# Attention stage of an eight-core graph kernel: another order on every engine, early loads in pieces

### Which function is being tuned?

```python
# x (16, 1024, 256), adj (16, 1024, 1024), float32
def layer0(h, adj, W, a1, a2, g1, b1, g2, b2, g3, b3):
    Wh = jnp.einsum('bnf,of->bno', h, W)
    ei, ej = Wh @ a1, Wh @ a2
    att = ei[:, :, None] + ej[:, None, :]
    att = _bn(att, g1, b1)                  # batch norm over graphs and columns
    att = jnp.where(att >= 0, att, 0.2 * att)
    att = _bn(att, g2, b2)
    att = jax.nn.softmax(att, axis=2)
    att = att * adj
    h_prime = jnp.einsum('bij,bjo->bio', att, Wh)
    h_prime = _bn(h_prime, g3, b3)          # needs mean and variance over all graphs
    return jax.nn.elu(h_prime)

h = jnp.maximum(_layernorm(x), 0.0)
x = x + layer0(h, adj, ...)
# layers 1 to 3: x = x + layer(relu(layernorm(x)), adj, ...), with weights W1, W2, W, weight
```

### Which lines change?

It writes another order of calls on every engine of the attention block: `sums` and `turn_inverse` go one tile earlier among TensorE's products, GpSimd's addition of tile 6 no longer lags a graph behind, `squares` of a graph goes to the graph after, and masks, logits, norms and inverses are interleaved in another way. `spread_inverse` is called at tile 1 and not at tile 2 of the next graph. The early loads for the layers, which were issued together at two points (two whole `x` graphs and four weights at tile 48; two times seven adjacency tiles on GpSimd's queue), are issued one piece a graph: half an `x` graph in each of graphs 4 to 7, one weight in each of graphs 8 to 11, one adjacency tile in each of 14 iterations from the third on. The computation, the instructions and the bytes loaded stay what they are, but for the number of transfers.

```diff
--- before.py
+++ after.py
@@ -746,7 +746,8 @@
 def attend_block(nc, S, keep, ahead, wh_dram, e_dram, z_dram, g3b3, early, x, adj_t, weights):
     B, N, D, T, KD, OWN = S.B, S.N, S.D, S.T, S.KD, S.OWN
     PR, YR, MR, HALF = 3, 3, 4, 512
-    LAG = 3
+    LAG = 4
+    FIRST_EARLY = 4
     CENTRED = KD + 1
     TILES = B * T
     with ExitStack() as ctx:
@@ -815,6 +816,8 @@
 
             for g in range(TILES):
                 b, t = graph_tile(g)
+                if t == 1 and b >= 1:
+                    spread_inverse(b - 1)
                 if g + ADJ < TILES:
                     e.wait_ge(mask_done, g + 1)
                     load_adj(g + ADJ)
@@ -822,18 +825,19 @@
                     e.wait_ge(relu_done, g + 1)
                     e.wait_ge(e_placed, b + 1)
                     load_e(b + 2)
-                if t == 2 and b >= 1:
-                    spread_inverse(b - 1)
                 if t == 4 and 1 <= b < B - 1:
                     e.wait_ge(pv_done, b * T)
                     load_wh(b + 1)
-                if g == (OWN + 4) * T:
-                    for q in range(2):
-                        e.dma_start(early["zx"][q][:], x[q].rearrange("(t p) d -> p t d", p=P)).then_inc(early_loaded, 16)
-                    for dst, src in zip(early["weights"], weights):
-                        e.dma_start(dst, src.rearrange("(k p) o -> p k o", p=P)).then_inc(early_loaded, 16)
+                if t == 5 and FIRST_EARLY <= b < FIRST_EARLY + 4:
+                    q, h = divmod(b - FIRST_EARLY, 2)
+                    part = slice(h * T // 2, (h + 1) * T // 2)
+                    e.dma_start(early["zx"][q][:, part, :],
+                                x[q].rearrange("(t p) d -> p t d", p=P)[:, part, :]).then_inc(early_loaded, 16)
+                if t == 5 and FIRST_EARLY + 4 <= b < FIRST_EARLY + 8:
+                    n = b - FIRST_EARLY - 4
+                    e.dma_start(early["weights"][n], weights[n].rearrange("(k p) o -> p k o", p=P)).then_inc(early_loaded, 16)
             spread_inverse(B - 1)
-            e.wait_ge(early_loaded, 16 * 6)
+            e.wait_ge(early_loaded, 16 * 8)
 
         def add_prob(e, b, t):
 
@@ -852,15 +856,14 @@
                     add_prob(e, b, t)
 
             for i in range(B + LAG):
-                add(i - 3, 6)
-                if i == OWN + 8:
-                    for q in range(2):
-                        e.dma_start(early["adjt"][q][:, 0:T - 1, :],
-                                    adj_t[q].rearrange("(t p) n -> p t n", p=P)[:, 0:T - 1, :]).then_inc(early_adjt, 16)
-                add(i - 2, 1)
-                add(i - 2, 2)
-                add(i - 2, 4)
-            e.wait_ge(early_adjt, 32)
+                add(i - 1, 1)
+                add(i - 1, 2)
+                add(i - 1, 4)
+                add(i - 1, 6)
+                if 2 <= i < 2 + OWN * (T - 1):
+                    q, t = divmod(i - 2, T - 1)
+                    e.dma_start(early["adjt"][q][:, t, :], adj_t[q, t * P:(t + 1) * P, :]).then_inc(early_adjt, 16)
+            e.wait_ge(early_adjt, 16 * OWN * (T - 1))
             e.wait_ge(fin, FIN_VAR)
             e.tensor_tensor(sc3[:, 4, :], sc3[:, 3, :], keep["minus_half"][:, 0:KD], ALU.pow).then_inc(fin_pow, 1)
 
@@ -911,12 +914,16 @@
                 e.transpose(p_zt[0:T, 0:P], rinv[:], ident[:]).then_inc(rinv_turned, 1)
 
             for i in range(B + LAG):
-                turn_inverse(i - 2)
-                products(i - 2, 7)
-                for t in range(6):
-                    products(i - 1, t)
-                sums(i - 1)
-                products(i - 1, 6)
+                products(i - 1, 7)
+                products(i, 0)
+                products(i, 1)
+                products(i, 2)
+                products(i, 3)
+                products(i, 4)
+                sums(i)
+                products(i, 5)
+                turn_inverse(i)
+                products(i, 6)
 
         @block.scalar
         def _(e):
@@ -933,6 +940,7 @@
             def place_e(b):
                 if not here(b):
                     return
+                e.wait_ge(e_loaded[b % 2], (b // 2 + 1) * 16)
                 after(e, y_done, b * T)
                 e.activation(p_e[:], eb[b % 2][:], ACT.Copy).then_inc(e_placed, 1)
 
@@ -980,28 +988,28 @@
                 e.activation(u_of(b)[:, o, :], p_u[:, o, :], ACT.Copy).then_inc(u_taken, 1)
 
             for i in range(B + LAG):
+                exp(i - 2, 3)
+                take(i - 3, 0)
+                high(i - 2, 1)
+                take(i - 3, 1)
+                squares(i - 4, 0)
+                exp(i - 2, 4)
+                relu(i - 2, 6)
+                relu(i - 2, 7)
+                exp(i - 2, 5)
+                exp(i - 2, 6)
+                place_e(i - 1)
+                relu(i - 1, 0)
+                relu(i - 1, 1)
+                exp(i - 2, 7)
                 exp(i - 1, 0)
+                relu(i - 1, 2)
                 relu(i - 1, 3)
                 exp(i - 1, 1)
                 relu(i - 1, 4)
-                squares(i - 3, 1)
+                squares(i - 4, 1)
                 exp(i - 1, 2)
                 relu(i - 1, 5)
-                exp(i - 1, 3)
-                take(i - 2, 0)
-                high(i - 1, 1)
-                take(i - 2, 1)
-                exp(i - 1, 4)
-                relu(i - 1, 6)
-                relu(i - 1, 7)
-                exp(i - 1, 5)
-                exp(i - 1, 6)
-                relu(i, 0)
-                exp(i - 1, 7)
-                place_e(i)
-                relu(i, 1)
-                squares(i - 2, 0)
-                relu(i, 2)
 
         @block.vector
         def _(e):
@@ -1078,32 +1086,32 @@
                 e.tensor_scalar(minus_centre[:], centre, -1.0, None, ALU.mult).then_inc(centre_done, 1)
 
             for i in range(B + LAG):
-                mask(i - 1, 3)
+                add(i - 1, 3)
+                logits(i - 1, 5)
                 logits(i - 1, 6)
                 logits(i - 1, 7)
                 mask(i - 1, 4)
                 mask(i - 1, 5)
                 add(i - 1, 5)
-                norm(i - 2, 0)
-                mask(i - 1, 6)
                 logits(i, 0)
                 logits(i, 1)
+                norm(i - 2, 0)
                 add(i - 1, 7)
+                mask(i - 1, 6)
+                mask(i - 1, 7)
+                invert(i - 1)
+                mask(i, 0)
+                logits(i, 2)
+                inverse_rows(i - 1)
                 norm(i - 2, 1)
                 if i == 2:
                     first_centre()
-                mask(i - 1, 7)
-                logits(i, 2)
                 logits(i, 3)
-                invert(i - 1)
-                mask(i, 0)
+                logits(i, 4)
                 mask(i, 1)
-                logits(i, 4)
-                inverse_rows(i - 1)
-                logits(i, 5)
                 mask(i, 2)
+                mask(i, 3)
                 low(i, 1)
-                add(i, 3)
             e.wait_ge(norm_done, B * KD)
             e.wait_ge(square_done, (B - 1) * KD)
             n = [0]
```

### What did one profiled run look like?

The page is one execution under the profiler, slowest core; times in us unless marked ns, Lnnn a source line. Parts: engine busy times, 40 slices in busy tenths (PEclk is TensorE's granted clock), DMA queues, the critical chain, the costliest instruction groups (busy, mean ns, idle before and its releaser), DMA issues. The chain is left out here.

```text
span 1034.7 us, 15059 instructions; the slowest of 8 cores (1017.2 to 1034.7 us)
## 1 busy us (share of the span) xinstructions
PE 889.6 (86%) x5764; PEld 549.5 (53%) x5764; DVE 824.8 (80%) x1223; ACT 676.3 (65%) x798; POOL 291.7 (28%) x122
## 2 busy tenths in 40 slices
PE   2999993671799999997979999999945999999988
PEld 2799992460344444443434444444423555766777
DVE  4777747797989999978959999999748746768752
ACT  3899972784867888766858888889531433353530
POOL 1112100000443344333524444555210030332420
PEclk9999995555899999997988999999967999999989
DMA  7588634652474666587996667666321001213001
GB/s 223 146 272 269 243 135 123 209 159 89 144 209 143 226 229 211 202 252 235 226 262 224 202 204 241 223 208 222 102 63 70 14 9 41 83 41 103 2 21 61
DMA packets 59288, 163.99 MB, mean 158 GB/s; under 512 B 5072, under 2 KB 28240, under 8 KB 55120
## 3 DMA queue, kind: packets, MB, share of 16 engines
q1 hardware_dynamic: 56816, 158.83, 47.7%
q0 software_dynamic: 2400, 4.19, 2.7%
HBM read 148.13 MB, written 19.07 MB: 162 GB/s over the span
## 5 line engine op out<-in xcount | busy, mean ns | idle before, releaser
L890 PE MATMUL c_p_u<-c_masked,wh 128*128 128x512 f32 x896 | 400.7, 602 | 16.5 <-DVE c_masked L1027 13.8
L890 PEld LDWEIGHTS c_p_u<-c_masked,wh 128*128 128x128 f32 x896 | 169.5, 193 | 220.5 <-issue 203.1
L846 POOL TENSOR_TENSOR c_acc<-c_acc,c_prob 128x1024 f32<-128x1024 f32 x48 | 151.3, 3152 | 201.9 <-DVE c_acc L846 184.8
L1027 DVE TENSOR_TENSOR c_masked<-c_prob,adjr 128x1024 f32<-128x1024 f32 x128 | 191.5, 1514 | 9.6 <-issue 8.0
L947 ACT ACTIVATE c_prob<-c_y,exp_bias,bend_sign 128x1024 f32<-128x1024 f32 x128 | 157.3, 1233 | 39.1 <-DVE c_y L1014 23.9
L930 ACT ACTIVATE c_y<-eb,relu_bias,relu_scale 128x1024 f32<-128x1024 f32 x128 | 156.0, 1233 | 17.0 <-PEq L330 15.4
L1014 DVE SCALAR_TENSOR_TENSOR c_y<-c_p_e,line_scale,c_y 128x1024 f32<-128x1024 f32 x128 | 158.7, 1269 | 3.5 <-ACT c_p_e L937 2.6
L846 POOL TENSOR_TENSOR c_acc<-c_prob 128x1024 f32<-128x1024 f32 x16 | 47.3, 2958 | 96.6 <-ACT c_prob L947 96.6
L282 PE MATMUL a_pw<-a_wt_hi,a_hth 128*128 128x256 f16 x256 | 70.4, 275 | 4.7 <-DVE a_htl L185 2.5
L229 ACT ACTIVATE a_h<-a_xin,a_shift,a_rstd 128x256 f32<-128x256 f32 x128 | 66.1, 599 | 12.6 <-DVE a_shift L179 12.6
L282 PE MATMUL a_pw<-a_wt_hi,a_htl 128*128 128x256 f16 x256 | 70.5, 275 | 0.0
(11 more groups left out here) (357 smaller groups left out, 1602.6 us busy)
## 6 DMA issues: line engine op xcount, KB each, us to landing
adjr<-in_adj_t SPq DMA_DIRECT2D x128, 512.0 KB, 5.0
a_xin<-in_x SPq DMA_DIRECT2D x16, 1024.0 KB, 9.2
wh_dram<-a_wh SPq DMA_DIRECT2D x16, 1024.0 KB, 10.8
wh<-wh_dram SPq DMA_DIRECT2D x16, 1024.0 KB, 7.8
b_tb<-tau_dram SPq DMA_DIRECT2D x16, 512.0 KB, 5.0
eb<-e_dram SPq DMA_DIRECT2D x16, 512.0 KB, 6.9
c_rinv_all<-z_dram SPq DMA_DIRECT2D x16, 512.0 KB, 4.7
adjr<-in_adj SPq DMA_DIRECT2D x16, 512.0 KB, 3.6
```

The source lines that it names most:

```text
L846: e.tensor_tensor(acc[:, b % 2, :], first, prob[:, g % PR, :], ALU.add).then_inc(acc_done, 1)
L890: mm = e.matmul(p_u[:, o, half(h)], w, p, start=(t == 0 and n < 2), stop=(t == T - 1 and n >= len(terms) - 2), skip_group_check=True)
L1027: e.tensor_tensor(masked[:, g % MR, :], prob[:, g % PR, :], adjr[:, g % ADJ, :], ALU.mult).then_inc(mask_done, 1)
```

### How long did it take before?

| what | value |
|---|---|
| time, median of 3 runs | 1042.17 us (1040.53 to 1070.5) |
| profiled execution | 1036.51 us |
| its span, slowest core (core 5) | 1034.7 us |
| span of core 4, the shortest | 1017.2 us |
| PE busy (matmul) | 889.6 us, 86% |
| DVE busy | 824.8 us, 80% |
| ACT busy | 676.3 us, 65% |
| POOL busy | 291.7 us, 28% |
| first and last start of an attention product, core 5 | 261.8 and 756.4 us |
| DMA over the span | 163.99 MB, mean 158 GB/s |

### What was predicted before the run?

The prediction took TensorE and VectorE together as the bound, at 28.6 us a graph. From 1042 us it took 22 us for the early loads' stalls and 3 us for the earlier inverse, giving 1017 us, range 1000 to 1038.

### Did it help?

The kernel now needs 2.9% less time.

The change took 1008.74 us, the kernel before on the same chip 1041.35 us: ratio 0.9712, 95% interval 0.9683 to 0.9741, about 30 us faster. In a second measurement it took 1008.19 us against 1036.32 us, ratio 0.9729 (0.9704 to 0.9754). In some executions the cores of one die show a lower granted clock and the time is longer: ratios and intervals leave these out, medians keep them (without them the second measurement is 1007.3 us against 1035.4).

A forecast was written before the change was run, and what follows sets the result against it.

The forecast's parts named there:

- A graph can't take less than 28.6 us, and only losses against that come back.: Quiet stretch: TensorE and VectorE both busy 30.0 of 30 us, no instruction removed, so the floor is 28.6 us a graph.
- The bulk loads cost 22 us over three periods of the slowest core, and the pieces give nearly all of it back.: Graphs 5 to 8, where early loads are issued together: 22.3 us lost over three quiet periods, nearly all expected back.
- In pieces the loads need 230 to 245 GB/s, below the 267 of the jam.: Half to one MB beyond roughly 6 MB a graph needs 230 to 245 GB/s; transfers ran at 267 during the loss.
- The adjacency tiles and the spread inverse wait behind the bulk.: Where early loads go together, these transfers queue behind them; TensorE falls to 26.4 and VectorE to 20.9 of 30 us.
- The order gives 3 us more, because the inverse is spread earlier; some in the first graphs and some at the end.: First graphs and end: the inverse spread a tile earlier and waited for later may give some us, counted as 3.
- The way to the other side: more masks beside GpSimd's additions.: VectorE without slack: more masks beside additions could lose 3 us a graph, 48 in all, giving about 1068 us.

### Why was the prediction right, and where its sizes were off?

The prediction was 1017 us (1000 to 1038), faster by over 2% with a chance of 0.56; the change took 1008.74 us against 1041.35 us, ratio 0.9712. **Main cause:** the loads for the layers, issued together at two points (the bulk), kept the DMA engines busy (shares of 0.87 and 1.02 in two stretches of 30 us, 0.66 in a quiet one) and made the attention stage's own transfers late; issued one piece a graph they cost little. A period is the time from one graph's inversion to the next. The four periods from graph 5 to 9 took 139.8 us before and 116.5 and 114.2 us in two profiled executions of the change (means of eight cores), where four undisturbed ones take 114.1. With the pieces put into the kernel before and nothing else changed, the time fell from 1034.76 to 1012.18 us (ratio 0.9791), and in a second measurement from 1036.32 to 1017.9 us (0.9822). With the new order and the loads left together it was 1037.46 us, ratio 1.0033. The rest is the order: beside the pieces it is worth another 9.7 us.

1. *A graph can't take less than 28.6 us, and only losses against that come back.* Right for the change. In quiet a period was 28.6 us before and is 28.5 us after, with TensorE busy 30.0 of 30 us in both. Single periods of 27.9 us occur with the old order, where a longer one stands next to them.

2. *The bulk loads cost 22 us over three periods of the slowest core, and the pieces give nearly all of it back.* Right. The pieces alone gave 18 to 23 us, and the four periods went from 139.8 to 115.0 us with them (mean of eight cores). *In pieces the loads need 230 to 245 GB/s, below the 267 of the jam.* The number came out, 244 to 245 GB/s in two stretches of the kernel after, with TensorE full. The comparison was lucky: 267 GB/s is no measure of what a jam moves. With the second bulk load in flight the engines were busy throughout (share 1.02) at 221 GB/s, less than the pieces need. And in one of the two profiled executions five cores still lost 0.9 to 6.9 us between graphs 7 and 9, the worst of them behind a 9.3 us wait for the 4 KB store of an inverse; why not in the other stays open.

3. *The adjacency tiles and the spread inverse wait behind the bulk.* Right, and it has several parts. SyncE's queue stands still until the 4 KB store of the inverse has landed: 13.9 us with the bulk in flight, 3.5 us in quiet. By the Trainium skill, page "DMA: Bandwidth & Descriptors", section "Queues, rings and completion order", a transfer's completion lands only after every earlier write from the same DMA engine, across its queues; the trace agrees as far as it goes, with those 13.9 us for 4 KB. In the new order with the loads together SyncE stood for 17.0 us. With that wait moved behind three more adjacency tiles it stood for 7.0, and only 6.3 of the 31.6 us that the bulk cost there came back. The other 25.3 hold that shorter wait, the transfers that are themselves late (a tile took up to 21.8 us to land, the broadcast inverse 15 us), and TensorE's granted clock, 0.62 of full speed on average from 530 to 545 us, where TensorE stood still for 10.5 us; no run takes these apart. On GpSimd's queue the cost goes with the bytes: seven early adjacency tiles in one load (1.8 MB) cost 9.9 and 9.5 us, all fourteen at one point 18.9 us. One tile a graph, from graph 9 on, left every period at 28.5 us.

4. *The order gives 3 us more, because the inverse is spread earlier; some in the first graphs and some at the end.* This term was too small, and its reason was not the one that the traces show. Side by side the change took 1008.19 us and the old order with the same pieces 1017.9 us: 9.7 us. The first graphs were the right place. From graph 0 to 5 the slowest core of the kernel before, core 5, took 153.6 us and core 5 with the change, in the execution of the second measurement, 146.0; from 5 to 9 137.3 and 114.1; from 9 to 15 171.1 and 171.1. So 7.6 us of the order and 23.2 of the pieces make up the about 30 us of the outcome, and nothing came at the end. With the old order some cores run in periods of 30.3 us there, while others run as fast as 143.2 us for the five; with the new order all take 146.0. The means, 146.1 and 146.0 us, show nothing of this, and the time goes by the slowest core. It could be seen in the trace of before: on core 5 TensorE was busy 28.7 of 30 us from 350 to 440 us, with transfers at 208 to 210 GB/s. The new order is no help against the bulk: there the bulk cost more than in the old one, 145.7 us for four periods against 139.8. Whether the earlier inverse does that was not tried alone.

5. *The way to the other side: more masks beside GpSimd's additions.* The mechanism exists, and the order moved it the other way. The mask went from 1514 to 1406 ns on average and GpSimd's addition from 3152 to 2453 ns. Two masks beside an addition took 4.48 us, without one 2.34 us. By the Trainium skill, page "SBUF — State Buffer", section "SBUF: two separate sides", a VectorE instruction with two SBUF inputs and a GpSimd instruction that reads SBUF lock each other out for a whole instruction; the trace agrees: those 2.14 us are most of an undisturbed addition of 2.37 us. In the 30.3 us periods a split of tile 1 on ScalarE waits for such a mask, and TensorE then waits 0.43 and 0.86 us, which is all its idle time in that period and 1.3 of the 1.8 us by which it is longer. That this chain is what the order breaks is read from the traces, and it is not the whole of it: masks as slow stand in a 27.9 us period of another core. No run undid that part alone, so which of the moved calls does it stays open.

The two parts don't simply add. The order alone was worth nothing with the bulk (ratio 1.0033) and 9.7 us with the pieces: with the bulk, what it gains on the slowest cores in the first graphs (153.6 to 146.0 us) goes again from graph 5 to 9 (139.8 to 145.7 us, means).

### What carries over to other kernels?

Loads for a later stage belong into the idle share of the DMA engines, in pieces that the ring of the running stage bridges: here 256 to 768 KB a graph, beside a ring of four 512 KB tiles, went without a loss in one profiled execution and with up to 7 us lost on a core in another, and each burst of 1.8 MB cost 9 to 10 us. Look at what else the issuing queue waits for: a wait for a 4 KB store took up to 17.0 us behind a burst. On several cores judge an order by the slowest core and by the spread of its periods, not by the mean, and by more than one execution.

### What did the runs show of the hardware?

The wait for a 4 KB store to HBM went from 3.5 us in quiet to 13.9 and 17.0 us with 3.7 MB in flight from another queue. With that burst the DMA engines were busy throughout and moved 228 GB/s over 51 us, less than the 244 to 245 GB/s that the kernel after moves at a busy share of 0.77 to 0.78; the burst's bytes are counted as written, in float16, and it reads float32. The old order has more than one steady period for the same work: 28.5 and 30.3 us, side by side on different cores of one run. While TensorE stood for 9.2 us, and just behind it, its granted clock was 0.50 of full speed, and the next 16 matmuls took 3.57 us that take 1.84 at 1.00.
